# Attention probabilities times V on TensorE: the four strips of 32 partitions in turn, groups divided by blocks of tokens

## The diff under test

Stage `j` no longer takes strip `j` of all eight groups. It takes groups `2j` and `2j + 1`, and for each group and head issues the four strips one after the other. The products, their number, the waits, the stages and the places of the results are as before.

```diff
-                for g in range(GROUPS):
+                for g in range(GROUPS // 4 * j, GROUPS // 4 * (j + 1)):
                     for h in range(HEADS0):
                         blk = ((g % 4) * HEADS0 + h) * 32
-                        ins = nc.tensor.matmul(PA[32 * j:32 * j + 32, 128 * g + DH * h:128 * g + DH * (h + 1)],
-                                               pt[32 * j:32 * j + 32, g // 4, blk:blk + 32],
-                                               vt[32 * j:32 * j + 32, g, DH * h:DH * (h + 1)], start=True, stop=True)
+                        for w in range(0, 128, 32):
+                            ins = nc.tensor.matmul(PA[w:w + 32, 128 * g + DH * h:128 * g + DH * (h + 1)],
+                                                   pt[w:w + 32, g // 4, blk:blk + 32],
+                                                   vt[w:w + 32, g, DH * h:DH * (h + 1)], start=True, stop=True)
                 ins.then_inc(S("l0_pv"), 1)
```

## The program it belongs to

```python
def _window_attn(xw, wq, wk, wv, wo):
    Bw, L, C = xw.shape          # L = 16 tokens, C = 96
    dh = C // NH                 # 6 heads of 16
    q = (xw @ wq).reshape(Bw, L, NH, dh)
    k = (xw @ wk).reshape(Bw, L, NH, dh)
    v = (xw @ wv).reshape(Bw, L, NH, dh)
    scores = jnp.einsum('binh,bjnh->bnij', q, k) * C ** (-0.5)
    aw = jax.nn.softmax(scores, axis=-1)
    y = jnp.einsum('bnij,bjnh->binh', aw, v).reshape(Bw, L, C)
    return y @ wo
...
x = x + _L0_conv_ref(_gn(x), ...)   # holds _window_attn
x = x + _L1_conv_ref(_gn(x), ...)   # the scan
x = x + _L2_conv_ref(_gn(x), ...)
x = x + _L3_conv_ref(_gn(x), ...)
```

## Baseline

| | before |
|---|---|
| time, median of 3 | 17449.07 us (17426.14 to 17457.33) |
| profiled execution | 17451.69 us, span 17449.9 us |
| TensorE matmul busy | 13544.6 us (78%) |
| VectorE busy | 13762.1 us (79%) |
| GpSimd busy | 10810.3 us (62%) |
| ScalarE busy | 9153.4 us (52%) |
| probabilities times V (L421), matmul | 566.6 us, 12672 instructions |
| probabilities times V (L421), weight load | 552.7 us, 12672 instructions |
| mean granted TensorE clock | 0.857 |

### Profiler output for the unedited kernel

The page is one execution under the profiler, slowest core; times in us unless marked ns, Lnnn a source line. Parts: engine busy times, 40 slices in busy tenths (PEclk is TensorE's granted clock), DMA queues, the critical chain, the costliest instruction groups (busy, mean ns, idle before and its releaser), DMA issues. The chain is left out here.

```text
span 17449.9 us, 148892 instructions
## 1 busy us (share of the span) xinstructions
PE 13544.6 (78%) x45110; PEld 5743.3 (33%) x45110; DVE 13762.1 (79%) x16228; ACT 9153.4 (52%) x14169; POOL 10810.3 (62%) x6179
## 2 busy tenths in 40 slices
PE   6777787777787777887777877778877778777786
PEld 3333333333333333333333333333333333333332
DVE  4888877888877888778877788887788777888875
ACT  4555555555555555555555555555555555555553
POOL 3666655666656666556666566665566665666655
PEclk8888888888888888888888888888888888888887
DMA  1121111212111211112121112111121211121111
GB/s 51 61 68 64 65 62 57 69 63 69 63 61 61 69 63 63 63 57 69 63 68 62 61 61 68 64 63 63 59 68 64 68 62 61 62 67 64 63 64 47
DMA packets 393264, 1100.01 MB, mean 63 GB/s; under 512 B 59507, under 2 KB 116597, under 8 KB 392231
## 3 DMA queue, kind: packets, MB, share of 16 engines
q1 hardware_dynamic: 392361, 1089.18, 19.2%
HBM read 930.35 MB, written 46.33 MB: 56 GB/s over the span
## 5 line engine op out<-in xcount | busy, mean ns | idle before, releaser
L813 POOL TENSOR_TENSOR hs<-hs,cc 128x1024 f32<-128x1024 f32 x3072 | 7285.0, 2372 | 3359.1 <-DVE hs L800 3234.3
L760 PE MATMUL PY<-hs,ident 128*128 128x512 f32 x12288 | 7072.1, 706 | 623.5 <-POOL hs L813 518.5
L777 ACT ACTIVATE da<-dt,neg_a 128x512 f32<-128x512 f32 x6144 | 4198.8, 715 | 5281.2 <-DVE hs L800 4431.4
L760 PEld LDWEIGHTS PY<-hs,ident 128*128 128x128 f32 x12288 | 2649.5, 222 | 3593.1 <-issue 2547.7
L787 DVE TENSOR_TENSOR PD<-u,PBB 128x512 f32<-128x512 f32 x3072 | 2125.9, 692 | 1128.1 <-PE PBB L750 952.7
L750 PE MATMUL PBB<-bc_s,sel 96*128 96x512 bf16 x3072 | 1305.5, 427 | 1665.3 <-DVE hs L800 1456.2
L788 DVE TENSOR_TENSOR PBB<-u,PBB 128x512 f32<-128x512 f32 x3072 | 2113.4, 688 | 0.0
L809 POOL COPY carry<-hs 128x2 f32<-128x2 f32 x1536 | 339.0, 221 | 2798.6 <-DVE hs L800 2798.6
L800 DVE TENSOR_TENSOR_SCAN hs<-da,carry,PD 128x512 f32<-128x512 f32 x1536 | 1955.3, 1273 | 2.9
L800 DVE TENSOR_TENSOR_SCAN hs<-da,carry,PBB 128x512 f32<-128x512 f32 x1536 | 1924.8, 1253 | 0.0
L800 DVE TENSOR_TENSOR_SCAN hs<-da,PD 128x512 f32<-128x512 f32 x1536 | 1860.3, 1211 | 3.7 <-ACT da L777 0.7
(11 more groups left out here) (214 smaller groups left out, 16652.8 us busy)
## 6 DMA issues: line engine op xcount, KB each, us to landing
cc<-c_rows SPq DMA_DIRECT2D x1536, 512.0 KB, 3.7
work<-f_rows SPq DMA_DIRECT2D x396, 256.0 KB, 4.0
work<-xp SPq DMA_DIRECT2D x396, 54.0 KB, 1.9
f_rows<-work SPq DMA_DIRECT2D x33, 416.0 KB
st<-xn SPq DMA_DIRECT2D x99, 128.0 KB, 2.4
x_back<-x_kept SPq DMA_DIRECT2D x33, 384.0 KB, 4.4
f_rows<-work SPq DMA_DIRECT2D x33, 384.0 KB
sq<-zc SPq DMA_DIRECT2D x396, 32.0 KB, 1.9
```

Source lines behind the costliest of these rows:

```text
L760: ins = nc.tensor.matmul(PY[:, t, :], ident[:], hs[:, n % NH, t, :], start=(s == 0), stop=(s == DS - 1))
L777: nc.scalar.activation(da[:, n % NS, t, :], dt[:, t, half(hf)], ACT.Exp, scale=neg_a[:, t, s:s + 1]) \
L813: nc.gpsimd.tensor_tensor(hs[:, n % NH], hs[:, n % NH], cc[:, q % NC, n % PER].unsqueeze(1).broadcast_to([128, DT_T, HALF]), ALU.mult).the ...
```

## A guess before measuring

TensorE was taken to bound the stretch: four stages falling from 15.3 to some 8 us save 7 us per image, 230 us over 33 images, counted as 200, giving 17250 us, range 17080 to 17410.

## Measured

The kernel now needs 2.3% less time.

The kernel takes 17042.71 us (17034.08 to 17052.58) after 17449.07 us before: 406 us less, ratio 0.977, 95% interval 0.9748 to 0.9792.

A forecast was written before the change was run, and what follows sets the result against it.

The forecast's parts named there:

- The limit: Probabilities times V, between the scan's state sums and broadcasts: TensorE bounds it; VectorE waits 331 us for the products over 33 images.
- The mechanism: Products of neighbours in four different corners of the array overlap, as the scores do at 57 ns per 192-column instruction.
- The size of a stage: A stage of probabilities times V takes about 1.5 to 2.5 us, some 8 us for four instead of 15.3.
- The scaling to all images: The 7 us saved in one image's four stages of products give 230 us over all 33 images.
- What passes on to the time: Of 230 us saved at VectorE's wait for the products, 200 counted, since some waiting moves to the next stage.
- The way to slower: Alternating strips stop loads overlapping the preceding product: four stages 15 us more, time near 17950 us; slower by over 0.2%: 0.05.
- The other way out: Instruction issue limits the products of probabilities times V, so nothing moves; chance of within 0.2%: 0.09.

## Review

### Why the prediction was wrong

The main cause of the outcome: the products (probabilities times V, 32 x 32 by 32 x 16 each), when their neighbours use the same input strip and the same output strip (one corner of the array), run at the pace of that corner, and the change puts neighbours into four corners, so that they overlap. The products fell from 566.6 to 159.6 us of TensorE's time, by 407 us, and the kernel became 406 us shorter. That the two figures agree so closely is partly chance: TensorE's busy time fell by 489.6 us in all, and with two corners in turn 317 us less of products went with 419 us less of time.

- **The limit: right.** The prediction said that TensorE sets the end of this stretch, with VectorE waiting. VectorE's wait for the products was 331.1 us and fell to 67.5 us. In the traced image, from the first stage to the end of the last, VectorE waited 8.5 us for the products and 3.8 us for the scan's broadcast before, and not at all after.
- **The mechanism: right, and shown.** It said that neighbours in different corners overlap. With two corners in turn a stage took 1.60 us instead of 3.21, with four 0.99 us. With the input strip fixed and four output strips in turn the kernel took 17047.82 us, as good as the change itself (17042.71 us); with the output strip fixed and two input strips in turn it took 17079.67 us. With only the banks in turn and the corner fixed it stayed at 17454.37 us against 17453.7 us. With the groups divided by blocks as in the change, but the strips one after another, it took 17344.32 us against 17442.03 us, and there, in the stage looked at in the trace, the matmuls followed faster only at the three changes of strip. So either strip is enough, and the alternation makes the gain, not the bank and not the division. The Trainium skill, page "TensorEngine Tiling (Array Packing)", section "Key Properties", says that different tiles can load and multiply in parallel; these runs agree (3.21 to 0.99 us a stage).
- **The size of a stage: wrong; this is the step that failed.** The prediction gave a stage 1.5 to 2.5 us, 8 us for four. The four stages of the same image measured 0.99, 1.48, 1.21 and 1.08 us, 4.8 us together. The 1.5 to 2.5 us were worked out from no row. The prediction had found that the attention's scores, which already take output strips in turn, need 57 ns for an instruction that would take some 177 ns alone. That is an overlap of 3.1 or more, and 15.3 us divided by 3.1 are 4.9 us; it was not applied. Of the 206 us by which the saving was forecast too small (200 instead of 406), this step makes some 117 us.
- **The scaling to all images: wrong, some 59 us.** It counted 15.3 us of products for every image, from one image; 566.6 us over 33 images are 17.2 us each. With the stages as measured the saving per image is 407 / 33 = 12.3 us, where the traced image gives 10.5 and the prediction had 7.
- **What passes on to the time: wrong, some 30 us.** It cut 230 to 200 us because waiting would move to the next stage. It overlooked that the products also hold up the scan's broadcast, which comes behind them in TensorE's order: VectorE's wait for that fell from 952.7 to 808.9 us, 143.8 us on top of the 263.6 us at the products' own wait. TensorE's state sums became 123.7 us shorter as well (7072.1 to 6948.4 us); in the traced image four of them after the third stage took 3.68 us at a granted clock of 0.53 before and 1.98 us at 1.00 after.

These state sums before, on the timeline, and their stretch by windows, before and then after (after each stretch and its length the busy us of PE, PEld, DVE, ACT and POOL, then the granted clock, the DMA share and GB/s):

```profile
1362.62 3.68 PE L760 MATMUL PY<-hs,ident 128*128 128x512 f32 x4
```

```profile
1362.60:1366.20 3.60, 3.60 (x7) 1.15 (x4) 0.00 (x0) 0.00 (x0) 0.00 (x0) 0.53 0.00 0
```

```profile
1315.50:1317.30 1.80, 1.80 (x8) 0.65 (x4) 1.20 (x2) 1.19 (x2) 1.72 (x3) 1.00 0.01 5
```

- **The way to slower: did not happen.** Loads kept overlapping the products: in a stage of 0.99 us TensorE's 96 loads were busy for 0.90 us. The other way out, that the supply of instructions is the limit, did not hold for the change, but lies further on: with every product issued twice in the four corners, TensorE stood 209.1 us in gaps that end 1.2 to 1.6 us after a transfer of its code, and the kernel took 17349.34 us.
- **Open.** Two corners in turn were already enough: 17022.66 us with 249.2 us of products. Four corners saved 68 us more at VectorE's two waits for TensorE and lost 53.7 us at the step that VectorE does for the scan's preparation (751 against 698 us with its wait for ScalarE; it was 749 us in the kernel before too). Of the 53.7 us, 16.1 lie in the step itself, which ended some 1.1 us after the GpSimd instruction that was under way at its start, where there was one. The other 37.6 us are a longer wait for ScalarE. Why the steps meet GpSimd and ScalarE at other moments was not found.

### What to carry to other kernels

Small products on one 32 x 32 corner of TensorE were paced by that corner here: put neighbours into different strips, of inputs or of outputs, whichever the data allows. Two in turn halved a stage and four cut it to a third (3.21, 1.60, 0.99 us). When a trace has a row of the same kind of overlap, divide by its factor instead of guessing a range. Price such a change by every wait behind TensorE's queue, not only by the wait for the products' own result.

### What the runs showed of the hardware that was not expected

- Changing the output strip alone, with one strip of inputs, gave stages of 0.99 us, the same as changing both. The Trainium skill, page "TensorE: Matmul & The Clock Gate", section "The mechanism" of its part on packing, says that loads overlap matmuls in flight only when the row group (the input strip) differs. This run differs from that: the row group was the same in a whole stage, and the measurement decides.
- The supply of instructions can be the limit. With every product issued twice, a stage has 192 matmuls and as many loads. Some stages ran them in one go (192 in 1.79 us). In others TensorE stopped, for 0.3 to 2.2 us at a time in the traced image, until 1.2 to 1.6 us after a 16 KB transfer of the instruction queue had ended. The second stage took 5.4 us from its first to its last product (1338.93 to 1344.30), as long as the 96 matmuls of before at a granted clock of 0.50 (5.30 us).
- The scan's preparation step on VectorE took 1.22 to 1.23 us in the 129 cases where no tensor-tensor instruction of GpSimd ran beside it. In the other 64 it ended some 1.1 us after the GpSimd instruction that was under way at its start, and so took up to 2.54 us in the kernel after the change. Runs with nearly the same products differ by some 50 us at this step and its wait for ScalarE, as told above.
